# Two output products moved ahead of the last queries and values in a two-layer conditioned linear-attention kernel

### Which function is being tuned?

```python
xn = layernorm(x)                                # 16 x 512 rows of 512
q, k, v = xn @ Wq + bq, xn @ Wk + bk, xn @ Wv + bv
k, v = masked(k, v)                              # mask per batch element and row
q = softmax(q by head, over its features)        # 16 heads of 32, then 8 heads of 64
k = softmax(k by head, over the 512 rows)
attn = einsum(k, v)                              # per head: features x features
y = einsum(q, attn)
h = layernorm(y) * (1 + scale) + shift           # scale, shift from cond @ W_emb
x = x + silu(h) @ W_out + b_out
```

### Which lines change?

TensorE's last six products of a step stood as queries 3, values 3, outputs 0, 1, 2, 3. They now stand as output 0, queries 3, output 1, values 3, outputs 2 and 3. VectorE's, ScalarE's and SyncE's lists are reordered for the same pieces; GpSimd's list stays. No piece is added or removed, and step 0 stays as it was.

```diff
--- before.py
+++ after.py
@@ -366,12 +366,11 @@
                 query_move(u, 1)
                 if Bu:
                     h_move(v, 2)
+                    h_move(v, 3)
                 key_move(u, 1)
-                if Bu:
-                    h_move(v, 3)
                 key_move(u, 2)
+                key_move(u, 3)
                 query_move(u, 2)
-                key_move(u, 3)
                 query_move(u, 3)
                 if Bu is None:
                     store_film_rows(0)
@@ -774,8 +773,8 @@
                     k_hi(2)
                 h_hi(3)
                 if A:
+                    k_hi(3)
                     query_exp(3)
-                    k_hi(3)
                     q_hi(2)
                     v_hi(3)
                     q_hi(3)
@@ -1213,12 +1212,9 @@
                 silu(2)
                 silu(3)
                 if A:
-                    query_after(3)
+                    v_lo(2)
                     k_lo(1)
                     k_lo(2)
-                    query_total(3)
-                    v_lo(2)
-                    query_part(3)
                 also("late")
 
                 def written(t):
@@ -1228,10 +1224,14 @@
 
                 written(0)
                 if A:
+                    query_after(3)
+                    k_lo(3)
+                written(1)
+                if A:
+                    query_total(3)
+                    query_part(3)
                     query_factor(3)
-                    k_lo(3)
                     v_lo(3)
-                written(1)
                 written(2)
                 written(3)
 
@@ -1516,12 +1516,18 @@
                 ys(3)
                 also("query0")
                 if A:
-                    for t in range(NT):
+                    for t in range(3):
                         values(t)
-                        if t < 3:
+                        if t < 2:
                             queries(t + 1)
-                for t in range(NT):
-                    output(t)
+                output(0)
+                if A:
+                    queries(3)
+                output(1)
+                if A:
+                    values(3)
+                output(2)
+                output(3)
 
             pe.wait_ge(pool_const, 4)
             pe.wait_ge(s_rows, 16 * 2)
```

### Where does the old version spend its time?

One profiled execution on the slowest core, in us unless ns is written; L12 is line 12 of the kernel. 1 busy time (PEld: TensorE's weight loads), 2 busy tenths in 40 slices (PEclk: granted clock), 3 DMA queues, 4 the chain that ended last, 5 costly groups with the idle time before them and its releaser, 6 DMA issues.

```text
span 1640.7 us, 29082 instructions
## 1 busy us (share of the span) xinstructions
PE 1575.6 (96%) x9442; PEld 801.3 (49%) x9442; DVE 1350.1 (82%) x2588; ACT 819.1 (50%) x1460; POOL 1050.1 (64%) x1089
## 2 busy tenths in 40 slices
PE   7889999999999999999998999999999999999995
PEld 3345444544455545454544555555545555555453
DVE  6888787688887978998888988888888888888884
ACT  3654355434554435665546554444555555445541
POOL 3466666565765666767767866676676666666752
PEclk9989999999999999999999999999999999999998
DMA  9447785677856767666676667766766667667534
GB/s 282 98 111 156 179 190 117 159 168 169 173 128 137 160 125 172 125 140 146 154 163 139 146 148 154 160 156 145 166 138 145 147 152 159 156 143 168 115 86 114
DMA packets 598656, 245.67 MB, mean 150 GB/s; under 512 B 544822, under 2 KB 553030, under 8 KB 598556
## 3 DMA queue, kind: packets, MB, share of 16 engines
q1 hardware_dynamic: 591756, 234.98, 64.5%
q10 hardware_dynamic: 6800, 9.44, 1.9%
HBM read 76.44 MB, written 33.69 MB: 67 GB/s over the span
## 4 chain that ended last, share of the span: by engine, by line
PE 74%; DVE 9%; POOL 4%; issue 4%; SPq 4%; DMA 3%; ACT 2%; DVEq 0%; POOLq 0%; ACTq 0%
PE ps L1405 63%; PE ps L1450 5%; PE ps L1467 4%; SPq L287 1%; DVE yh L1049 1%; PE ps L1377 1%; SPq L277 1%; POOL qf L425 1%; DVE ybs L1030 1%; POOL qhl L425 1%; DVE kf L1025 1%; DVE Vs L1105 1%; PE ps L1354 1%; DMA x_mid<-xr 1%; DVE yh L1101 1%
## 5 line engine op out<-in xcount | busy, mean ns | idle before, releaser
L1405 PE MATMUL ps<-wsp,xT 128*128 128x512 f16 x3072 | 680.5, 381 | 18.7 <-DVE Vs L1105 15.5
L1405 PEld LDWEIGHTS ps<-wsp,xT 128*128 128x128 f16 x3072 | 297.2, 98 | 377.0 <-DVE Vs L1105 25.3
L1405 PE MATMUL ps<-xT,wsp 128*128 128x512 f16 x1536 | 352.3, 379 | 1.6 <-DMA xT<-khl 1.3
L1405 PE MATMUL ps<-wsp,hT 128*128 128x512 f16 x1536 | 338.1, 380 | 12.8 <-DMA hT<-hhl 12.8
L425 POOL TENSOR_TENSOR xr<-xin,bo 128x512 f32<-128x512 f32 x128 | 159.2, 1274 | 179.4 <-DMA x_mid<-xr 84.1
L639 ACT ACTIVATE kf<-kf,nkmax 128x512 f32<-128x512 f32 x128 | 92.0, 718 | 345.1 <-DVE nkmax L1025 345.1
L1405 PEld LDWEIGHTS ps<-wsp,hT 128*128 128x128 f16 x1536 | 150.6, 98 | 195.0 <-DMA hT<-hhl 13.4
L1405 PEld LDWEIGHTS ps<-xT,wsp 128*128 128x128 f16 x1536 | 146.2, 98 | 161.3 <-issue 3.0
L425 POOL TENSOR_TENSOR qhl<-qf,qhl 128x512 f16<-128x512 f32 x128 | 153.4, 1198 | 99.2 <-ACT qhl L686 99.2
L425 POOL TENSOR_TENSOR qf<-qf,rq 128x512 f32<-128x512 f32 x128 | 170.6, 1333 | 72.0 <-DVE rq L1089 72.0
L425 POOL TENSOR_TENSOR xh<-xh 128x512 f16<-128x512 f32 x126 | 154.4, 1226 | 81.6 <-ACT xh L631 81.3
(11 more groups left out here) (143 smaller groups left out, 2018.7 us busy)
## 6 DMA issues: line engine op xcount, KB each, us to landing
gb<-film_rows SPq DMA_DIRECT2D x32, 512.0 KB, 4.7
x_mid<-xr SPq DMA_DIRECT2D x64, 256.0 KB, 5.2
xin<-x_mid SPq DMA_DIRECT2D x16, 1024.0 KB, 5.4
out<-xr SPq DMA_DIRECT2D x64, 256.0 KB, 4.4
xin<-in_x SPq DMA_DIRECT2D x15, 1024.0 KB, 5.4
madd<-in_mask_BxS_ik SPq DMA_DIRECT2D x16, 256.0 KB, 3.5
wsp<-in_L_cond_W_emb ACTq DMA_DIRECT2D x4, 1024.0 KB, 6.1
madd<-in_mask_BxSx_fk SPq DMA_DIRECT2D x16, 256.0 KB, 3.4
```

The source lines that it names most:

```text
L1405: last = mm(ps[:, into, :], stationary(a, k), moving(b, k), start=(n == 0), stop=(n == 11))
```

### How fast was the old version?

| what | value |
|---|---|
| time, median of 3 | 1649.08 us (1647.66 to 1653.73) |
| the profiled execution: its time, its span | 1642.93 us, 1640.7 us |
| TensorE matmul busy | 1575.6 us, 96% |
| VectorE, GpSimd, ScalarE busy | 82%, 64%, 50% |
| TensorE waited before matmuls of y, values or queries for VectorE's low values | 15.8 us, 13 times |
| TensorE's share of the chain that ended last | 74% |
| transposing DMA, issue to landing | median 3.1 to 3.3 us |

### What was predicted before the run?

The prediction took TensorE to bound the kernel. Its terms, -6.0 + 5 + 8 = +7 us, less about 1 us absorbed by other waits, gave 1655 us, range 1641 to 1669.

### Did it help?

The edit cost 2.5% of the run time.

The kernel after takes 1690.96 us (median; 1688.13 to 1692.43) against 1648.37 us before: a ratio of 1.0252, 95% interval 1.023 to 1.0273. It is slower by 42.6 us.

The account below looks back on a forecast made before the run.

Parts of the forecast that it names:

- The mask's chain: First layer: queries 2's reciprocal goes behind four operations, the mask slips 2.5 to 3 us, VectorE waits before the fourth eviction.
- its price: First layer, waits before y: ten ordinary steps at about 0.5 us, four with extra VectorE work at 2 us each.
- The second layer was called safe: Second layer: TensorE is busy for 701.40 of 702 us, so moving products about can gain nothing there.
- The gain: First layer: attention's waits for the last transposed keys, 6.0 us in four steps, all expected back.

### Why was the prediction wrong?

The forecast was 1655 us, between 1641 and 1669, some 6 us slower; the time was 1690.96 us, 42.6 us slower. The way was right and the size was missed in both layers: +30 us in the first, where about 6 were forecast, and +16 us in the second, where nothing was.

**Main cause.** Most of the loss comes from one place in VectorE's list, which was reordered together with TensorE's. The new list puts the sum, scale and reciprocal of queries 2, together with the maximum and shift of queries 3, behind a low value, two low keys and an output's eviction. With only those three operations put back ahead, and all else of the change kept, the kernel took 1656.07 us: 35 of 42.6 us. With, in addition, VectorE's reduction over the next mask moved to where the mask is long there, it took 1647.59 us, ratio 0.9997 to the kernel before (0.9984 to 1.001). That second edit was not tried on the kernel before, so how much of the last 8 us is TensorE's new order itself stays open.

**The mask's chain was right, its price too low.** The prediction read that the reciprocal of queries 2 would slip, GpSimd's work on queries 2 and 3 with it, then the mask, and that VectorE would stop for it ahead of the fourth eviction. This is what the trace shows: in the step looked at the reciprocal stands 9.9 us ahead of attention's start instead of 14.0, and VectorE waits 57.1 us in all for the mask instead of 18.8. With the mask's reduction moved alone the waits before y fell to 8.2 us and the time to 1669.2 us. The price was 0.5 us of wait before y for each of ten ordinary steps and 2 us for each of four steps in which VectorE has extra work at its begin, 13 us in all. Measured, the waits before y between 95 and 883 us were 30.3 us in 15 places instead of 6.8 in 6, a rise of 23.5 us:

- Steps with 2.7 us or more of such extra work are seven in the trace of the kernel before, and not four. Their waits rose by 0.3 to 3.0 us, 16.3 us in all. Three of the seven, with a reduction over a weight in place of four short operations, had shown a wait of 0.54 us or none before, and rose by 2.8 to 3.0 us each.
- Seven steps with less or no extra work had no wait before and 0.4 to 1.6 us each now, 5.6 us in all, a little over the forecast 0.5 us.
- The other 1.6 us lie at the layer's first y, which begins at the same time in both kernels and gives no loss; only the attention ahead of it ran faster.

Once its slack is used up, a step pays a delay in full. A step that had a wait of 0.46 us before shows it: the mask began 1.7 us later against attention (3.3 us ahead of it instead of 5.0), and the wait rose by 1.7 us, to 2.17 us. One of the reductions over a weight, in the kernel before; y had no wait behind it there and has 2.93 us in the kernel after:

```profile
651.55 2.28 DVE L880 TENSOR_REDUCE kam<-wsp 128x4 f32<-128x2048 f32 x1
```

**The second layer was called safe, and lost 16 us.** The prediction said that moving products about could gain nothing there, since TensorE was busy for 701.40 of 702 us. That holds for gains. It says nothing about how close the other engines run behind it. In that layer the low values 0 ended just when TensorE wanted them for its product of queries 2 (in a step of the kernel before, the weight load behind them waited 0.23 us and the matmuls did not). The residual sums on GpSimd start when the stores have landed, the stores stand behind the last query move, and the root for y's norm stands behind the sums. The last query move went late with queries 2, the sums began 4.5 us behind attention's start instead of 1.9, and TensorE waited 0.5 to 1.2 us in twelve steps and 3.1 us in the first one, 12.8 us in all instead of 0.5. With queries 2 put back these waits were 1.7 us. With only two of the four stores issued earlier they were 5.3 us, 3.1 of them still in the first step, and the whole kernel took 1680.35 us. The prediction held no term for this chain; it is the step that failed most plainly, since a full engine with no margin behind it was taken for a layer that can't change.

**Slower matmuls behind the waits were left out.** A wait before y was counted as its own length. Over the first layer TensorE's busy time rose from 738.28 to 748.57 us for the same work, and the granted clock was 0.98, where it was 1.00 before. The rows show where: behind six of the seven waits of 2.9 us and more, y's twelve matmuls or the product behind them ran slow, 12.0 us over their usual time in all; the kernel before has one such row in the stretch, its first attention, with 1.6 us over. In the second layer the 3.11 us wait cost 2.9 us more in this way. So about 13 of the 47 us of span are slower matmuls. They come with the waits and are no cause of their own: the kernel with the three operations put back and the reduction moved had a clock of 0.985 and the time of the kernel before. A step of the kernel after, y's twelve matmuls behind a wait and the next y's:

```profile
734.60 1.44 PE L1467 MATMUL ps<-As,qT 128*128 128x128 f16 x12 [2.99 <-issue]
735.83 3.74 PE L1405 MATMUL ps<-xT,wsp 128*128 128x512 f16 x12
739.41 0.83 PE L1467 MATMUL ps<-As,qT 128*128 128x128 f16 x12
```

The twelve took 1.44 us behind the wait and 0.83 us otherwise, and the product behind them 3.74 us where 2.75 us is usual. The granted clock between 785 and 795 us, where such a pair stands, is 0.66, and 1.00 between 570 and 590 us, where the matmuls kept their time behind a wait of 3.08 us. The Trainium skill, TensorE: Matmul & The Clock Gate, section "What's actually happening", names two states of the array's clock, 1.2 GHz when idle and 2.4 GHz when busy; the rows agree with a fall to the lower one behind the wait.

**The sum.** In the first layer 23.5 us of waits before y, 10.3 us of slower matmuls and one new wait of 3.8 us for a small product's input from VectorE, which is gone with the mask's reduction moved alone, less 6.0 us of attention's waits and 1.4 us of waits for low values, make the 30 us. In the second 12.3 us of waits for low values and 3.6 us of busy time make the 16 us.

**The gain was right.** The prediction gave back 6.0 us of attention's waits for the last keys, since their low part and their move stand earlier. After the change no such wait is left. With TensorE's order changed alone, and the old lists, attention waited 14.1 us for keys and the kernel took 1672.53 us; so the other lists did need a change, and only one piece of it went to the wrong place.

**Why a late entry in a list costs so much here.** In the step looked at VectorE stood for 2.94 us at the reduction over the mask, which nothing needs before the next step's key sums, and evicted the fourth output only behind it, at 513.22 us, though TensorE had ended that product at about 511.3 us. The Trainium skill, PSUM — Partial Sum Buffer, section "Engine vs sequencer instructions", says that the queues of ScalarE, VectorE and GpSimd are strict FIFO. The runs agree: besides this eviction, with GpSimd's roots put ahead of the residual sums the sums began 8.1 us behind attention's start instead of 4.5, and that kernel took 1777.6 us.

### What carries over to other kernels?

When one engine is 100% busy, ask of every other engine by how much its result is early, and compare a planned slip with the smallest of these margins and not with the busy share; here margins near 0 us turned a slip of 2.6 us into a wait of 0.5 to 1.2 us in twelve steps. Before a price from one step is multiplied, list which steps have no slack left: here they were seven and not four. When work is moved behind another piece, follow what it feeds through every in-order list to the end, the queue of stores included: three small operations on VectorE decided 35 us. And put a wait for something late and rarely urgent, as the reduction over the next step's mask, where it has long arrived.

### What was not expected of the hardware?

Of the kernel after's waits before y between 95 and 883 us, the eight under 2.3 us were followed by matmuls at their usual time, and six of the seven from 2.93 to 3.89 us by slower ones, at once (y's twelve in 1.44 instead of 0.83 us, behind 2.99, 3.28, 3.32 and 3.89 us) or one product later, as here behind the wait of 2.93 us, with 4.44 us where 2.75 is usual:

```profile
682.48 0.83 PE L1467 MATMUL ps<-As,qT 128*128 128x128 f16 x12 [2.93 <-issue]
683.15 4.44 PE L1405 MATMUL ps<-xT,wsp 128*128 128x512 f16 x12
...
904.29 4.45 PE L1405 MATMUL ps<-wsp,xT 128*128 128x512 f16 x12 [1.98 <-DVE qf L1073]
```

The length of a wait alone doesn't tell: no slower ones followed the wait of 3.08 us, nor one of 3.55 us in the kernel before, and the last row, from between the two layers, is slow behind only 1.98 us.
